# The imaginary halves of two complex products on GpSimd, the real halves on VectorE

## The diff under test

The six operations of `complex_product` are cut in two. VectorE keeps the three of the real half; GpSimd gets the three of the imaginary half, with a scratch tile `tmp_im` of its own. The factors eq signal a semaphore `eqs` on which both engines wait. The second product needs both halves of the first: VectorE waits for GpSimd's (`uq_im`) and GpSimd for VectorE's (`uq_re`). `scores` on TensorE waits for both halves of the second (`q1` and `q2`). In GpSimd's order the two halves stand behind the inverse square root of segment a's first norm.

```diff
+        tmp_im = sb("tmp_im", [P, SEG])
...
+            def imaginary_part(out, a, b, made, n, first):
+                alone(G.tensor_tensor(out, a[0], b[1], ALU.mult), s["pooled"], n + 1)
+                alone(G.tensor_tensor(tmp_im[:], a[1], b[0], ALU.mult), s["pooled"], n + 2)
+                alone(G.tensor_tensor(out, out, tmp_im[:], ALU.add), made, first)
+
+            def queries(i):
+                pool.wait_ge(s["eqs"], i * 2 + 2)
+                imaginary_part(uq[:, 1], (cbr[:, 2], cbr[:, 3]), (eq[:, 0], eq[:, 1]), s["uq_im"], i * 4, i + 1)
+                pool.wait_ge(s["uq_re"], i + 1)
+                imaginary_part(qq[:, 1], (uq[:, 0], uq[:, 1]), (cbr[:, 0], cbr[:, 1]), s["q2"], i * 4 + 2, i + 1)
...
                 if a is not None:
                     first_deviation(a)
                 if b is not None:
+                    queries(b)
                     root_mean_square(b)
                     second_deviation(b)
...
             def turned_queries(step, i):
-                V.tensor_tensor(eq[:, 0], ep, cs, ALU.mult).then_inc(s["dv"], 1)
-                step.n += 1
-                step(V.tensor_tensor(eq[:, 1], ep, sn, ALU.mult))
+                V.tensor_tensor(eq[:, 0], ep, cs, ALU.mult).then_inc(s["eqs"], 1)
+                V.tensor_tensor(eq[:, 1], ep, sn, ALU.mult).then_inc(s["eqs"], 1)
...
-            def complex_product(step, out, a, b, last):
-
-                step(V.tensor_tensor(out[0], a[0], b[0], ALU.mult))
+            def real_part(step, out, a, b, last):
+
+                step(V.tensor_tensor(out, a[0], b[0], ALU.mult))
                 step(V.tensor_tensor(tmp[:], a[1], b[1], ALU.mult))
-                step(V.tensor_tensor(out[0], out[0], tmp[:], ALU.subtract))
-                step(V.tensor_tensor(out[1], a[0], b[1], ALU.mult))
-                step(V.tensor_tensor(tmp[:], a[1], b[0], ALU.mult))
-                last(V.tensor_tensor(out[1], out[1], tmp[:], ALU.add))
+                last(V.tensor_tensor(out, out, tmp[:], ALU.subtract))
 
             def state_queries(step, i):
 
-                complex_product(step, (uq[:, 0], uq[:, 1]), (cbr[:, 2], cbr[:, 3]), (eq[:, 0], eq[:, 1]), step)
+                def last(ins):
+                    ins.then_inc(s["uq_re"], 1)
+
+                dve.wait_ge(s["eqs"], i * 2 + 2)
+                real_part(step, uq[:, 0], (cbr[:, 2], cbr[:, 3]), (eq[:, 0], eq[:, 1]), last)
 
             def score_queries(step, i):
 
                 def last(ins):
                     ins.then_inc(s["q1"], 1)
 
-                complex_product(step, (qq[:, 0], qq[:, 1]), (uq[:, 0], uq[:, 1]), (cbr[:, 0], cbr[:, 1]), last)
+                dve.wait_ge(s["uq_re"], i + 1)
+                dve.wait_ge(s["uq_im"], i + 1)
+                real_part(step, qq[:, 0], (uq[:, 0], uq[:, 1]), (cbr[:, 0], cbr[:, 1]), last)
...
             def scores(i):
 
                 pe.wait_ge(s["q1"], i + 1)
+                pe.wait_ge(s["q2"], i + 1)
                 pe.wait_ge(s["btc"], i * 2 + 2)
```

More of the change, by code:

```diff
@@ L211, in block_kernel @@
                  "dtr_ps xpre_in conv xc zsilu x_tr rep_bc th_in dtheta thsq damp folded viol_in ok_ps okd angle "
-                 "sincos expd keys parts ends u_half g_half y_half q1 bt_ps g_ps btc xds u_ps gsm states y_ps "
+                 "sincos expd keys parts ends u_half g_half y_half q1 q2 eqs uq_re uq_im pooled bt_ps g_ps btc xds u_ps gsm states y_ps "
                  "gated gsq sq_ps o_ps rmsin rms x1r var2 rstd2 xn2 x2T_ps x2T lg_ps diff pexp probs "
```

## The computation

```python
lora = jnp.tanh(x @ theta_w1) @ theta_w2
theta = jnp.clip(theta_base + lora, -THETA_CLIP, THETA_CLIP)
lambda_eff = lambda_base + viscosity_eta * theta ** 2
log_z = complex(-lambda_eff * dt, theta * dt)
...
cumlog = jnp.cumsum(lz, axis=1)                       # per chunk of 64 positions
diff = cumlog[:, :, None] - cumlog[:, None, :]
A = jnp.where(mask, jnp.exp(diff), 0.0)
scaled_B = A * bc[:, :, None]
S_intra = jnp.einsum('btshk,bshp->bthpk', scaled_B, xc)
S_total = jnp.exp(cumlog)[:, :, :, None, :] * state[:, None] + S_intra
y = jnp.einsum('bthk,bthpk->bthp', cc, S_total).real
```

## Where the time went without the edit

| what | value |
|---|---|
| time, median of 3 runs | 762.33 us (759.96 to 763.73) |
| profiled execution: its time, its span | 759.2 us, 757.5 us |
| PE busy | 571.8 us (75%) |
| DVE (VectorE) busy | 514.2 us (68%) |
| ACT (ScalarE) busy | 347.5 us (46%) |
| POOL (GpSimd) busy | 30.9 us (4%) |
| chain that ended last, by engine | PE 54%, DVE 26%, issue 11%, ACT 7%, POOL 1% |
| mean granted TensorE clock | 0.825 |

### Profiler output for the unedited kernel

One profiled execution on the slowest core, in us unless ns is written; L12 is line 12 of the kernel. 1 busy time (PEld: TensorE's weight loads), 2 busy tenths in 40 slices (PEclk: granted clock), 3 DMA queues, 4 the chain that ended last, 5 costly groups with the idle time before them and its releaser, 6 DMA issues.

```text
span 757.5 us, 34916 instructions
## 1 busy us (share of the span) xinstructions
PE 571.8 (75%) x15984; PEld 489.8 (65%) x15984; DVE 514.2 (68%) x1308; ACT 347.5 (46%) x560; POOL 30.9 (4%) x48
## 2 busy tenths in 40 slices
PE   4336747778798889888888779788978886688765
PEld 1133626567776777776767677677767775677665
DVE  4868687967787778957787787877886766441020
ACT  1542225545555456444645555555644462223423
POOL 2000000001000100000000100010000000010000
PEclk9757568999788789879798979798987897888668
DMA  7400031002300131003200230013111110011001
GB/s 241 109 0 2 2 99 29 4 4 74 60 14 5 40 76 30 5 3 100 45 4 4 57 74 17 5 31 87 30 25 38 45 32 3 3 43 25 10 2 17
DMA packets 70552, 28.31 MB, mean 37 GB/s; under 512 B 53328, under 2 KB 65792, under 8 KB 70144
## 3 DMA queue, kind: packets, MB, share of 16 engines
q1 hardware_dynamic: 70400, 26.02, 15.0%
HBM read 11.33 MB, written 6.29 MB: 23 GB/s over the span
## 4 chain that ended last, share of the span: by engine, by line
PE 54%; DVE 26%; issue 11%; ACT 7%; POOL 1%; DVEq 0%; ACTq 0%; POOLq 0%
PE bank L1111 51%; PE bank L1119 3%; DVE cv L751 2%; DVE tmp L909 1%; DVE arena L908 1%; DVE arena L907 1%; DVE tmp L906 1%; ACT t L543 1%; DVE arena L905 1%; DVE arena L841 1%; DVE arena L910 1%; DVE stats L672 1%; ACT L563 1%; DVE xn L996 1%; DVE arena L927 1%
## 5 line engine op out<-in xcount | busy, mean ns | idle before, releaser
L534 ACT ACTIVATE wx<-bank 128x512 f32<-128x512 f32 x128 | 76.5, 597 | 82.4 <-PE bank L1111 82.4
L1111 PE MATMUL bank<-wx,t 128*32 128x32 f32 (+1 forms) x2048 | 68.5, 253 | 25.4 <-ACT t L543 12.1
L1111 PEld LDWEIGHTS bank<-wx,t 128*32 128x32 f32 (+1 forms) x2048 | 61.4, 162 | 32.3 <-issue 30.1
L1111 PE MATMUL bank<-hot_u,tab 128*32 128x128 f32 x2048 | 73.6, 311 | 6.6 <-issue 6.6
L1111 PE MATMUL bank<-hot_d,tab 128*64 128x128 f32 x1024 | 67.5, 291 | 14.5 <-DVE hot_d L652 14.5
L1111 PEld LDWEIGHTS bank<-hot_u,tab 128*32 128x32 f32 x2048 | 69.2, 127 | 9.2 <-issue 8.6
L1111 PE MATMUL bank<-arena 64*32 64x64 f32 (+2 forms) x2560 | 52.2, 249 | 28.5 <-DVE arena L910 11.1
L1111 PEld LDWEIGHTS bank<-hot_d,tab 128*64 128x64 f32 x1024 | 61.6, 147 | 16.1 <-issue 15.4
L543 ACT ACTIVATE t<-bank,im_row 128x512 f32<-128x512 f32 x64 | 40.4, 682 | 60.5 <-PE bank L1111 60.5
L1111 PEld LDWEIGHTS bank<-arena 64*32 64x32 f32 (+2 forms) x2560 | 44.8, 142 | 35.7 <-issue 34.7
L1111 PE MATMUL bank<-xnT,early 128*128 128x512 f32 (+1 forms) x96 | 53.9, 691 | 3.4 <-ACT xnT L449 2.1
(11 more groups left out here) (184 smaller groups left out, 987.9 us busy)
## 6 DMA issues: line engine op xcount, KB each, us to landing
arena<-cv SPq DMA_DIRECT2D x128, 64.0 KB, 2.0
xin<-in_L_attn_x SPq DMA_DIRECT2D x8, 256.0 KB, 3.1
tab<-in_expert_tables SPq DMA_DIRECT2D x1, 2048.0 KB, 7.9
wdn<-in_w_down SPq DMA_DIRECT2D x2, 1024.0 KB, 14.7
x_scratch<-x SPq DMA_DIRECT2D x8, 256.0 KB, 2.6
x_scratch<-xn SPq DMA_DIRECT2D x8, 256.0 KB, 3.0
xh<-x_scratch SPq DMA_DIRECT2D x16, 128.0 KB, 3.0
res<-x_scratch SPq DMA_DIRECT2D x32, 64.0 KB, 2.5
```

Of the source, the lines that this page charges most:

```text
L534: A.activation(wx[:, :, g * SLOTS:(g + 1) * SLOTS], bank[SEL_BANKS[layer][n % 4]][:].rearrange("p (o n) -> p n o", n=TOK), ACT.Copy).then_ ...
L1111: return T.matmul(o, l, r, start=start, stop=stop)
```

## On the chip

Slower: a run takes 1.9% more time than it did.

The changed kernel took 775.11 us (median of 10 runs, 769.72 to 778.48) against 761.92 us for the kernel before beside it (10 runs, 753.17 to 768.4): a ratio of 1.019, 95% interval 1.0147 to 1.0232. It is slower by 13 us. The profiled execution took 776.9 us, its span is 775.2 us.

What follows compares the result with a forecast made beforehand. TensorE was taken to set most of the end, waiting 11.1 us in all for the last query products. Collision losses against 2.2 us gained gave 0.5 to 1.5 us later per segment, 4 to 12 us; predicted 767 us, range 749 to 780.

Steps and rivals of the forecast that it cites:

- the sum: Over the eight segments: net 0.5 to 1.5 us later in each, 4 to 12 us in all, about 768 us.
- That the engines would hinder each other: VectorE and GpSimd stream from the same memory; norm rows and real half run just when GpSimd reads, so a collision is expected.
- GpSimd's product at 1.2 us: One product of the imaginary half on GpSimd: estimated between 1.0 and 1.6 us, 1.2 in the middle, three of them 3.7 us.
- The norm rows 2 to 3.6 us later, of which 0.9 us is hidden: VectorE's norm rows beside GpSimd's first imaginary half end 2 to 3.6 us later; TensorE's backlog hides 0.9 us.
- The second product in 5.8 us instead of 4.4: If the engines collide, second product and half together take 3.7 + 2.1 = 5.8 us instead of 4.4.
- credit for the work that VectorE loses: The 2.2 us a segment that the first product gains, set against the losses from the collision.
- The other side: Engines don't collide: masked scores up to 4.4 us earlier, TensorE saves about 1.5 us a segment, about 750 us; faster 0.33.

## Looking back

### Why the prediction was right in direction and cause, and too small in size

The forecast was 767 us, slower, with 749 to 780 as the range; 775.11 us was measured, 13.2 us above the kernel before instead of the 4 to 12 us that the sum gave. The range would also have held a gain of 12 us, and "slower" was given a chance of only 0.50, so it is the mechanism, and not the range, that is tested below.

The main cause of the outcome: GpSimd's first imaginary half starts together with the four rows of the other segment's first norm on VectorE, and VectorE's rows wait for GpSimd. With the change three of the four rows take 1.4 us each in the passes with both, where each took 0.34 us, and in a middle pass the four together take 3.25 us longer; TensorE's wait for them rises from 12.0 to 24.7 us. Moving only the start of that half behind the rows, with the same work on the same engines, brought the kernel from 775.11 to 759.38 us (1.019 and 0.9952 of the kernel before). Adding three idle GpSimd products at the place of that half to the unchanged kernel alone cost 3.4%.

- **That the engines would hinder each other** was the step on which the direction rested, and no row of before showed it. It held: 0.69 us became 1.64 us for two of the three operations of the second real half, 0.34 became 1.4 us for a norm row. The Trainium skill, SBUF — State Buffer, section Who interferes with whom, says that a VectorE instruction with two SBUF inputs contends with a GpSimd instruction that reads SBUF; the trace agrees with its 1.64 us. In the same section the Trainium skill says that VectorE in a two-port mode, which an operation with one tile as input can enter, contends with GpSimd too; the norm rows, with one tile as input, were stretched to 1.4 us, but no row here shows in which mode they ran.
- **GpSimd's product at 1.2 us**, guessed between 1.0 and 1.6 us: 1.27 us undisturbed, 1.6 to 1.7 us beside VectorE's products. The Trainium skill, GPSIMD Engine Reference, section 3.1 (Elementwise — side-by-side cycle accounting), measures 4497 ns for a two-input operation of 2048 elements; scaled to 512, 1.12 us is the estimate by it, a little under the trace's 1.27 us.
- **The norm rows 2 to 3.6 us later, of which 0.9 us is hidden**: they took 4.36 instead of 1.11 us, 3.25 us longer, inside the forecast. In that middle pass TensorE waited 0.95 us for them where it had not waited. But in the pass at 128 to 145 us, where TensorE had waited for them before too, it waited 4.14 us instead of 1.42.
- **The second product in 5.8 us instead of 4.4**: from the start of VectorE's half to the end of GpSimd's it took 5.2 us (312.26 to 317.44), as the two overlap a little. Not foreseen: the small state operation right behind is caught too and takes 1.29 us instead of 0.29. With only the second product split the kernel took 766.45 us, ratio 1.0057, so this collision is a side cost, not the cause.
- **What failed is the size of the sum: its credit for the work that VectorE loses was too large.** Over eight segments the forecast's terms come to 9 to 22 us for the late norm rows (2 to 3.6 less 0.9 us each), 11 us for the second product (5.8 less 4.4) and a credit of 17.6 us (2.2 each). The runs give the terms by differences between kernels. The collision with the rows was worth 15.7 us (775.11 against 759.38 us with GpSimd's start held back). The second product, split alone, cost 3.4 us (766.45 against 763.07 us for the kernel before beside it). Taking the first product's half off VectorE as well, without the collision with the rows, gained 7.1 us (766.45 to 759.38). Each of these ratios is known to about half a per cent, 3 to 4 us, so the last two are rough. Even so the credit was about twice what it brought or more, and the second product's cost was put too high as well; the two errors nearly cancel, and that the sum came close is in part luck. The differences hold in this order only: the first split without the second cost 20 us (783.15 us).
- **The sum was also written too narrow.** Its own terms add up to 0.3 to 1.9 us a segment, 2 to 15 us in all, and not 0.5 to 1.5 and 4 to 12; the middle of 4 to 12 us is 770 us, not 768.
- **Why the credit brings so little** is argued, not shown: the rows decide when TensorE may start its transposes and projections, and the shorter products come after that. In the profiles TensorE's idle time before the matmuls that need the queries fell from 12.5 to 4.5 us, while that before the next ones, which need the masked scores, rose from 10.5 to 13.5 us, most of it as "issue", idle time for which the profile names no releaser; "issue" as a whole rose from 55.4 to 64.9 us. Over all waits, 12.7 us more for the rows, 9.5 us more of "issue", 6.7 us more busy time of TensorE and 11.7 us less waiting for queries and masked scores by name make 17.2 us, near the 17.7 us between the two spans.
- **The busy time was missing from the sum.** TensorE's instructions are the same, and it is busy 6.7 us longer. A new wait of 4.14 us is followed by low granted clock, and that pass alone holds 4.2 us of it, by the rows below.
- **The other side**, 750 us if nothing collides, was not reached even with the first collision taken away: 759.38 us. There the second product still collides.

TensorE in that early pass, in the kernel before and then in the changed one (start, duration, idle time before):

```profile
129.11 0.63 PE L1119 MATMUL bank<-ident,xn 128*128 128x128 f32 x4 [1.42 <-DVE xn L703]
129.58 1.04 PE L1119 MATMUL bank<-ident,cv 128*128 128x128 f32 x8
130.54 1.16 PE L1111 MATMUL bank<-wx,xh 32*64 32x64 f32 x64
131.65 3.98 PE L1111 MATMUL bank<-xnT,early 128*48 128x512 f32 x8
```

```profile
134.25 1.09 PE L1134 MATMUL bank<-ident,xn 128*128 128x128 f32 x4 [4.14 <-DVE xn L716]
135.13 1.91 PE L1134 MATMUL bank<-ident,cv 128*128 128x128 f32 x8
136.98 1.99 PE L1126 MATMUL bank<-wx,xh 32*64 32x64 f32 x64
138.89 6.00 PE L1126 MATMUL bank<-xnT,early 128*48 128x512 f32 x8
```

The same four groups take 10.99 instead of 6.81 us. The granted clock of three stretches of the changed kernel (busy time of each engine, then the clock as a share of the full 2.4 GHz):

```profile
137.00:139.00 2.00, 2.00 (x66) 1.88 (x66) 1.88 (x3) 0.28 (x1) 0.00 (x0) 0.50 0.03 8
...
141.00:143.00 2.00, 2.00 (x3) 0.94 (x4) 1.97 (x2) 0.53 (x2) 1.92 (x2) 0.50 0.00 0
143.00:145.00 2.00, 1.90 (x4) 0.38 (x2) 2.00 (x2) 2.00 (x4) 1.92 (x2) 0.90 0.00 0
```

After 4.14 us of idling the clock stands at 0.50, the lower level of 1.2 GHz, until past 143 us. In the kernel before, it stands at 1.00 through the same four groups. How much of the 13 us of the medians the clock makes up in all the passes was not isolated. Nor is it settled why the first split alone costs more (1.0305) than both together (1.019); that the second split relieves a VectorE that is late anyway is a guess.

### What to carry to other kernels

Work given to an idle GpSimd is not free for VectorE: before moving it, look at what VectorE runs at that very time, not only at what it is relieved of, and ask which of those operations another engine waits for. A product that may start early can be held back with one semaphore until VectorE's urgent operations are through; here that one wait was worth 16 us, though GpSimd's products then still met less urgent operations of VectorE. And busy time taken off an engine is not time taken off the kernel: before it is set against a loss in full, ask whether it lies before the same wait. Here a credit of 17.6 us brought about 7.

### What the runs showed of the hardware

- A VectorE operation of 128x128 with one tile and two per-partition scalars, 0.34 us alone, took 1.4 us beside a GpSimd product of 128x512, about as long as one GpSimd product; GpSimd's product kept its 1.27 us. Four short VectorE operations in a row lost 3.2 us to three GpSimd products, with no shared data.
- Two streams of 128x512 products, one on each engine, settled at 1.64 us on VectorE and 1.6 us on GpSimd, where they take 0.69 and 1.27 us alone: 1.64 us for a pair instead of 1.96 us in turn. Side by side the two engines made an imaginary and a real half in 5.2 us, where VectorE alone made both in 4.4 us.
- The granted clock was 0.50 after TensorE had idled for 4.14 us, and 0.56 after 2.92 us in the kernel with the idle products; after 0.95 us in a middle pass it was 1.00, and after 2.93 us in a late pass of the kernel with the idle products it was 1.00 as well.
